# First feed-forward with keys: order of ScalarE's copies and of GpSimd's steps, and W2's mean taken by TensorE

## The edit

ScalarE's `high` moves from strip 0 to strip 1 and stands behind `copy_aT(n - 3, 1)`. GpSimd's `add_bias(n)` moves ahead of `split(n + 1)`. The sums over the absolute values of W2 are no longer made by VectorE's two reductions and a small product: TensorE multiplies the mean weights with all 2048 columns in four accumulating fp32 products into `ps_p`, before the first product of the first block, and VectorE reduces the 512 columns of the result. The threshold and the comparison of W2 move ahead of VectorE's loop, and its ternary step from strip 6 to strip 2.

```diff
+    def row_mean(self, pe, ps):
+        pe.wait_ge(self.pool, 3)
+        for k in range(4):
+            if k % 2 == 0:
+                pe.wait_ge(self.abs_done, 3 + k // 2)
+            i = self.nc.tensor.matmul(ps, self.mean_w[:], self.absw[:, 1, 512 * k:512 * k + 512], start=(k == 0),
+                                      stop=(k == 3))
+        i.then_inc(self.rows_done, 1)
+
+    def column_mean(self, v, ps):
+        v.wait_ge(self.rows_done, 1)
+        self.link(v, self.nc.vector.tensor_reduce(self.colsum[:, 1:2], ps, AX_X, ALU.add))
...
@@ vector
                 prep.ternary(v, 0)
-                prep.sums(v, 1)
                 stats(1)
+                prep.column_mean(v, ps_p[:].rearrange("p j x -> p (j x)"))
+                prep.threshold(v, 1)
+                prep.compare(v, 1)
                 for n in range(NALL):
                     on(n + 1, normalise)
                     for f in range(FC):
                         on(n, rest, f)
                         if n == 0:
-                            if f == 1:
-                                prep.threshold(v, 1)
-                            elif f == 4:
-                                prep.compare(v, 1)
-                            elif f == 6:
+                            if f == 2:
                                 prep.ternary(v, 1)
@@ gpsimd
                     on(n - 2, rsqrt_out)
+                    on(n, add_bias)
                     on(n + 1, split)
-                    on(n, add_bias)
@@ scalar
                         on(n, gelu, f)
-                        if f == 0:
-                            on(n + 1, high)
                         if f == 1:
                             on(n - 3, copy_aT, 1)
+                            on(n + 1, high)
@@ tensor
                 prep.mean(pe, 0)
+                prep.row_mean(pe, ps_p[:].rearrange("p j x -> p (j x)"))
                 pe.wait_ge(prep.ready[0], 1)
...
-                        if n == 0 and f == 2:
-                            prep.mean(pe, 1)
```

More of the change, by code:

```diff
@@ L122, in __init__ @@
         self.mean_done = sem("prep_mean_done")
+        self.rows_done = sem("prep_row_sums_done")
         self.pool = sem("prep_pool_chain")
@@ L164, in mean @@
         pe.wait_ge(self.sums_done, i + 1)
-        self.nc.tensor.matmul(self.ps[i], self.mean_w[:], self.colsum[:, i:i + 1], start=True, stop=True
+        self.nc.tensor.matmul(self.ps, self.mean_w[:], self.colsum[:, i:i + 1], start=True, stop=True
                               ).then_inc(self.mean_done, 1)
+    def row_mean(self, pe, ps):
[9 more added lines that the diff above has]
+        self.link(v, self.nc.vector.tensor_reduce(self.colsum[:, 1:2], ps, AX_X, ALU.add))
     def threshold(self, v, i):
         nc, thr = self.nc, self.thr
-        v.wait_ge(self.mean_done, i + 1)
-        self.link(v, nc.vector.tensor_scalar(thr[:, 0, i:i + 1], self.ps[i], 1e-8, 0.5, ALU.max, ALU.mult))
+        if i == 0:
+            v.wait_ge(self.mean_done, 1)
+        self.link(v, nc.vector.tensor_scalar(thr[:, 0, i:i + 1], self.colsum[:, 1:2] if i else self.ps, 1e-8, 0.5,
+                                             ALU.max, ALU.mult))
         self.link(v, nc.vector.tensor_scalar(thr[:, 1, i:i + 1], thr[:, 0, i:i + 1], -1.0, None, ALU.mult))
@@ L301, in feed_forward_keys @@
         uT_stored = [sem(f"uT_stored{s}") for s in range(2)]
-        prep = Preparation(nc, ctx, a, c, [y[:, 0:1] for y in ps_y],
+        prep = Preparation(nc, ctx, a, c, ps_y[0][:, 0:1],
                            m.KK[:, 0:NP // 2].rearrange("p (i k) j -> p i (k j)", i=2),
```

## The program it belongs to

```python
def _ternary(w):
    scale = jnp.maximum(jnp.mean(jnp.abs(w)), 1e-08)
    w_t = jnp.clip(jnp.round(w / scale), -1.0, 1.0)
    return w + jax.lax.stop_gradient(w_t - w)
h = jnp.einsum('bsd,fd->bsf', x, _ternary(W1)) + b1
h = jax.nn.gelu(h, approximate=False)
out = jnp.einsum('bsf,df->bsd', h, _ternary(W2)) + b2
...
x = x + 0.5 * _L0_ffn_ref(_layernorm(x, axis=-1), ...)
K = jnp.einsum('btd,hd->bth', _layernorm(x, axis=-1), Wk) + bk
u = k / (jnp.linalg.norm(k, axis=-1, keepdims=True) + EPS)
```

## Baseline

| | us |
|---|---|
| Time, median of 3 runs | 1152.47 (1150.38 to 1153.01) |
| Profiled execution, its own time | 1156.12 |
| Span of the profiled execution | 1154.4 |
| TensorE busy (matmul), whole span | 944.1 (82%) |
| VectorE busy | 806.3 (70%) |
| ScalarE busy | 526.4 (46%) |
| GpSimd busy | 300.2 (26%) |

### One profiled run, no edit

The page is one execution under the profiler, slowest core; times in us unless marked ns, Lnnn a source line. Parts: engine busy times, 40 slices in busy tenths (PEclk is TensorE's granted clock), DMA queues, the critical chain, the costliest instruction groups (busy, mean ns, idle before and its releaser), DMA issues. The chain is left out here.

```text
span 1154.4 us, 28424 instructions
## 1 busy us (share of the span) xinstructions
PE 944.1 (82%) x11460; PEld 726.2 (63%) x11460; DVE 806.3 (70%) x2566; ACT 526.4 (46%) x1083; POOL 300.2 (26%) x254
## 2 busy tenths in 40 slices
PE   3799999999977696778894174783589999999998
PEld 1466767676764576566893153573467777777766
DVE  6777777777648897968367797977266666666663
ACT  4577777777742131312232032110156565655574
POOL 3254443535220000000000000000366454555440
PEclk9899999999998695979798585887699999999999
DMA  5253635355249352334550000055443343433231
GB/s 150 62 128 83 157 100 148 108 139 115 78 138 228 102 133 81 94 102 123 137 165 26 2 4 3 4 149 111 112 118 83 92 101 92 101 92 91 66 74 55
DMA packets 185518, 113.92 MB, mean 99 GB/s; under 512 B 85808, under 2 KB 178352, under 8 KB 184752
## 3 DMA queue, kind: packets, MB, share of 16 engines
q1 hardware_dynamic: 168496, 95.38, 32.4%
q10 hardware_dynamic: 16896, 16.78, 4.7%
HBM read 49.16 MB, written 37.75 MB: 75 GB/s over the span
## 5 line engine op out<-in xcount | busy, mean ns | idle before, releaser
L1651 DVE TENSOR_TENSOR out_h_rest<-out_ps_h,out_h_high 128x512 f16<-128x512 f32 x128 | 88.5, 691 | 100.3 <-ACT out_ps_h L1713 99.7
L1561 POOL TENSOR_TENSOR T<-T,out_bv_rows 128x512 f32<-128x512 f32 x16 | 20.3, 1270 | 483.3 <-DMA out_bv_rows<-in_bqkv 481.6
L1712 ACT ACTIVATE out_h_high<-out_ps_h,b_columns 128x512 f16<-128x512 f32 x128 | 88.2, 689 | 110.8 <-PE out_ps_h L1794 109.7
L393 DVE TENSOR_TENSOR ffn_h_rest<-ffn_ps_h,ffn_h_high 128x512 f16<-128x512 f32 x128 | 87.6, 686 | 67.9 <-ACT ffn_ps_h L565 67.5
L653 PE MATMUL ffn_ps_y<-w_ternary,ffn_h_high 128*128 128x256 f16 x512 | 118.9, 274 | 0.0
L653 PE MATMUL ffn_ps_y<-w_ternary,ffn_h_rest 128*128 128x256 f16 x512 | 118.8, 274 | 0.0
L1806 PE MATMUL out_ps_y<-w_ternary,out_h_high 128*128 128x256 f16 x512 | 118.2, 273 | 0.3 <-DVE out_h_rest L1651 0.3
L1806 PE MATMUL out_ps_y<-w_ternary,out_h_rest 128*128 128x256 f16 x512 | 118.2, 273 | 0.0
L564 ACT ACTIVATE ffn_h_high<-ffn_ps_h,b_columns 128x512 f16<-128x512 f32 x128 | 87.8, 686 | 56.8 <-PE ffn_ps_h L639 56.6
L639 PE MATMUL ffn_ps_h<-ffn_xT_high,w_ternary 128*128 128x512 f16 x256 | 100.8, 394 | 15.1 <-DVE ffn_h_rest L393 10.8
L639 PE MATMUL ffn_ps_h<-ffn_xT_rest,w_ternary 128*128 128x512 f16 x256 | 100.7, 393 | 0.0
(11 more groups left out here) (186 smaller groups left out, 2191.1 us busy)
## 6 DMA issues: line engine op xcount, KB each, us to landing
ffn_x<-in_x SPq DMA_DIRECT2D x16, 512.0 KB, 4.6
x_scratch<-ffn_x_out ACTq DMA_DIRECT2D x16, 512.0 KB, 4.5
aT_scratch<-ffn_aT SPq DMA_DIRECT2D x16, 512.0 KB, 5.3
inv_aT<-aT_scratch SPq DMA_DIRECT2D x16, 512.0 KB, 4.5
T<-x_scratch SPq DMA_DIRECT2D x16, 512.0 KB, 3.8
out_x<-out_x ACTq DMA_DIRECT2D x10, 512.0 KB, 3.3
uT_scratch<-ffn_uT SPq DMA_DIRECT2D x16, 256.0 KB, 5.0
inv_uT<-uT_scratch SPq DMA_DIRECT2D x16, 256.0 KB, 4.4
```

The lines of the kernel that those rows point to most:

```text
L393: nc.vector.tensor_tensor(hl[n % 2][:, f], ps_h[f % 3][:], hh[n % 2][:, f], ALU.subtract).then_inc(hl_done, 1)
L1561: nc.gpsimd.tensor_tensor(v0[s], v0[s], bv[:].unsqueeze(1).to_broadcast(group), ALU.add).then_inc(biased, 1)
L1651: nc.vector.tensor_tensor(hl[k % 2][:, f], ps_h[f % 3][:], hh[k % 2][:, f], ALU.subtract).then_inc(hl_done, 1)
L1712: nc.scalar.activation(hh[k % 2][:, f], ps_h[f % 3][:], ACT.Gelu, bias=c.b1[:, f:f + 1])
```

## Forecast, written ahead of the run

TensorE was taken to set the pace, so only its idle time and the start could be won. Steady blocks 5 us plus start 2.5 us made about 7.5 us, so 1145 us, range 1139 to 1151.

## On the chip

The edit saved 1.5% of the run time.

The kernel with the change took 1135.53 us (median of 4 runs, 1133.93 to 1137.41) against 1151.43 us for the kernel before (4 runs, the three of the table above and one more). The ratio of the runs is 0.9847, with a 95% interval of 0.9826 to 0.9868: some 15 to 20 us less. The two medians lie 15.9 us apart, a quotient of 0.9862 within that interval. The profiled execution took 1137.41 us, with a span of 1135.7 us, 18.7 us under the span of before.

What follows compares the result with a forecast made beforehand.

Steps and rivals of the forecast that it cites:

- the turned copy's place: ScalarE copying the turned block before the normalised block's high part ends TensorE's 0.67 us key-product wait from the fourth block on.
- The gain of the steady blocks: From the fourth block on, thirteen or so blocks each lose one TensorE wait: up to 8 us, counted as 5.
- the discount for VectorE: In the steady blocks VectorE, next in line, may take back some of the up to 8 us, so 5 counted.
- the late high part: ScalarE's copy of the normalised block's high part comes about 0.7 us later; its transposes have most of a block to spare.
- The start: First blocks: VectorE drops its 2.3 us sum over W2, TensorE gains four fp32 products; net gain 2.5 us.
- The four fp32 products: On TensorE at the start, 512 columns each, from about 12.9: some 4 us at full clock, up to 8 at half.
- VectorE's first remainder: At the start, dropping the 2.3 us sum over W2 ends a delay of this remainder (23.96), awaited by TensorE at 24.69.
- an earlier load: At the start, the earlier ternary step and load bring the block to its end sooner; no size of its own.

## Looking back

### Why the prediction was right on the cause and too small in its size

The main cause of the measured gain is that TensorE no longer waits for ScalarE's turned copy in 12 of the 16 blocks, 0.93 us each. With ScalarE's order changed alone the kernel took 1141.72 us against 1153.53 us of the kernel before on the same chip, and a block took 18.05 us instead of 18.97; with all of the change except that order, it took 1151.14 us and a block 18.98 us. The forecast was 1145 us, range 1139 to 1151, and 1135.53 us came.

- **That the turned copy's place ends a wait in each block: right.** The copy was forecast 3.3 us after the start of strip 0's activation pair (150.6 against 147.32); in the trace after it ended 3.0 us behind that start, 1.55 us before TensorE's key product started.
- **The gain of the steady blocks, "up to 8 us; VectorE, next in line, may take some of it back, so I count 5": this is the step that failed.** From block 3 to block 15 the change gave 10.5 us, twice that: 12 waits went, and the distance from block to block fell from 18.97 to 18.05 us. The mechanism was right and the term too small, by two things. First, the wait was priced by the idle time of its row, 0.67 us, and it cost 0.93 us from start to start. TensorE's products overlap, and the row counts idle time only from the modelled end of the last one. The period of a block was in the timeline of before, and so were the starts around the wait: 0.94 us from the last product to the key product, where a running stream has 0.11. In ten blocks of the kernel before TensorE was busy 183.10 us of 189.74, and the same work took 180.46 us after, less than that busy time itself. The Trainium skill, in Perfetto Trace Analysis, section Identifying the Most-Contended Engine, says that the busy share of matmuls is not a good measure of how close one is to the roofline (the engine's peak rate), because pipelined products look smaller in the trace. This trace agrees that the share misleads, though here the busy time came out 2.64 us too long and not too short. Second, the discount for VectorE had no row behind it. With the wait gone TensorE has no idle time in those ten blocks, and VectorE is busy 142.59 us of the 180.46: it took nothing back.
- **That the late high part would do no harm: right.** Forecast 0.7 us later, it starts 2.91 us after the start of strip 0's pair instead of 2.66, and no new wait shows in the blocks. That it left the place ahead of strip 1's pair did not matter either: with the turned copy first and the high part still ahead of that pair, the block took the same 18.05 us.
- **The start, "net I count 2.5 us": near in size (3.7 us by block 3), but by another way.** The four fp32 products took 5.39 us, inside the 4 to 8 us forecast, and the first strip started at 18.00 instead of 17.04. VectorE's first remainder, which was to come sooner without the sums over W2, did not: strip 3, which waits for it, started at 24.99 against 24.70. The gain arose one block later, as these windows from the first strip of block 1 to that of block 2 show, the first of the kernel before and the second of the kernel after:

```profile
33.94:55.26 21.32, 17.09 (x97) 10.24 (x98) 16.55 (x44) 11.13 (x18) 5.64 (x4) 0.84 0.20 50
```

```profile
33.61:51.80 18.19, 14.41 (x96) 9.15 (x97) 16.10 (x43) 11.04 (x18) 5.67 (x4) 1.00 0.32 59
```

  Block 1 went from 21.32 to 18.19 us, at a granted clock of 1.00 instead of 0.84 (2.4 GHz throughout, where before part of it ran at 1.2 GHz). Before, TensorE stood idle for 3.45 us ahead of the second strip of that block, and the granted clock was 0.50 from 38.40 to 43.00 behind it. After, VectorE was done sooner with W2's ternary step (29.77 instead of 36.05) and with the next block's statistics, and TensorE stood idle for 1.19 us there and kept its clock. Of the 3.13 us, 2.68 are busy time (17.09 to 14.41 us).
- **GpSimd's new order, of which the forecast counted only an earlier load.** It left out that the bias sum would run beside VectorE's normalisation, which then took 3.18 us instead of 1.38. The order seems to pay all the same: with the old order and the rest of the change, block 3 started 1.9 us later, because the bias sum held the next load; that is one trace of each kernel, and the times (1138.29 against 1135.53 us) overlap.
- **The parts of the start do not add up in the traces.** Without ScalarE's order, W2's sums and GpSimd's order brought block 3 only 0.7 us forward, and ScalarE's order alone 0.5 us, against 3.7 us for all of them. In those two profiles, and in the one without GpSimd's order, block 1 ran at a clock of 0.83 to 0.92 and took 20.5 to 21.1 us, so in the profile of the whole change most of the start's gain comes with the clock of block 1. The times do not show that the parts fail to add up: ScalarE's order alone gave 11.8 us and the rest of the change alone 2.4 us, together 14.2 us, and the whole 15.9 us, a difference within the intervals.

What stays open is the rest of the measured 15.9 us beyond the 14.2 us by which block 15 starts sooner, and how much of the start's gain each of the two smaller parts has in an average run, since each kernel has one profile. From the first product of the second stage (the inverse) to the first one of the LDL factorisation behind it, where no instruction changed, the profile of after is shorter by 6.3 us (260.9 against 267.2 us); the four other kernels took 262.9 to 266.0 us there. It may be a spread from run to run; that was not tested.

### What to carry to other kernels

Price a wait of TensorE by the distance of starts around it, compared with the same distance in an undisturbed stream; the idle time of the row can be too low, here 0.67 us of 0.93. The whole price came back here because TensorE had no other wait in those blocks: its idle time in the ten blocks was 6.64 us, ten times that of the row. Look in each in-order queue for a short step that another engine waits for and that stands behind a step with a wait of its own, and move it ahead; here that cost nothing elsewhere. Take a discount for "the next engine" only where a row shows that engine near its limit.

### What the runs showed of the hardware

VectorE and GpSimd held each other up in several places where both worked on SBUF tensors. Beside GpSimd's bias sum, VectorE's four normalising instructions took 3.18 us instead of 1.38. With the change but ScalarE's old order, W2's comparison took 3.38 us instead of 1.29, and with the change but GpSimd's old order the bias sum beside W2's ternary step took 4.39 us instead of 2.34:

```profile
20.16 2.35 POOL L536 TENSOR_TENSOR ffn_x_plus_bias<-ffn_x,half_b_rows 128x1024 f32<-128x1024 f32 x1
20.21 3.38 DVE L193 TENSOR_SCALAR KK<-w_raw,thresholds 128x2048 f32<-128x2048 f32 x1
```

```profile
25.97 2.58 DVE L198 SCALAR_TENSOR_TENSOR w_ternary<-w_raw,thresholds,KK 128x2048 f16<-128x2048 f32 x1
26.36 4.39 POOL L536 TENSOR_TENSOR ffn_x_plus_bias<-ffn_x,half_b_rows 128x1024 f32<-128x1024 f32 x1
```

In the trace after, the normalisation began at 21.15, the bias sum ended at 23.21, and the normalisation ended 1.1 us later, not more than it needs alone. The comparison ended 1.1 us behind the bias sum (23.59 against 22.51), and in the other kernel the bias sum ended 2.2 us behind the ternary step (30.75 against 28.55). So the one that came second looks blocked until the other's end rather than slowed throughout. The Trainium skill, in SBUF — State Buffer, section "SBUF: two separate sides", says that the two engines share a port pair as an exclusive lock, for VectorE instructions in a 2-port mode or, against a GpSimd instruction that reads SBUF, with two SBUF inputs, and that the loser fully blocks for the whole instruction of the other; the trace agrees with the blocking, and no run here shows which of VectorE's instructions are of these kinds.

The same four fp32 products took 5.39, 6.28 and 6.54 us in three kernels whose code ahead of them is the same. Their weight loads start 0.85 us apart at first and 0.43 us apart from 16.29, 18.05 and 18.67 on. The granted clock in the profile's rows is 1.00 over all of these products, so the rows do not show what the change of pace was.
